# A four-layer graph network: the units' second projection as three 16-bit passes of split rows and weights

## The edit

The weights of the second projection are split into a 16-bit high part (ScalarE) and a low part (VectorE), in the space of the first projection's fp32 weights, while layer 0 runs. The relu of the normalized rows writes their 16-bit high part, and a new VectorE operation per unit, `rows_low`, writes the low part; both lie in the space of the fp32 rows. The two fp32 matmuls per unit become six 16-bit ones. In the 28 units of the main stretch the second projection moves from start + 5 to + 6 and the transposes of the unit rows from + 8 to + 9.

```diff
+        w2_hi = w_all[:, 512:768].bitcast(F16).rearrange("p (c d) -> p c d", c=C)
+        w2_lo = w_all[:, 768:1024].bitcast(F16).rearrange("p (c d) -> p c d", c=C)
...
         def ht_of(i):
-            return ht[i % 2] if i < FIRST_LATE else ht_late[i % 2]
+            rows = (ht[i % 2] if i < FIRST_LATE else ht_late[i % 2]).bitcast(F16)
+            return rows[:, 0:D], rows[:, D:2 * D]
...
+                if k == 16:
+                    dve.wait_ge(sem["w2_high"], 1)
+                    nc.vector.tensor_tensor(w2_lo, w[:, 2, :, :], w2_hi, ALU.subtract).then_inc(sem["w2_low"], 1)
...
+            def rows_low(i):
+                dve.wait_ge(sem["ht2_ready"], i + 1)
+                nc.vector.scalar_tensor_tensor(ht_of(i)[1], ps[:, bank_t(i), 0:D], 0.0, ht_of(i)[0],
+                                               ALU.max, ALU.subtract).then_inc(sem["ht2_low"], 1)
...
                 normalize2(i)
+                rows_low(i)
                 values2(i)
                 unit_rows(i)
...
                     unit_rows(late_at["project2"][n - 1])
+                if n in late_at["transposes2"]:
+                    rows_low(late_at["transposes2"][n])
...
+                if h == 28:
+                    act.wait_ge(sem["w1_low"], 1)
+                    nc.scalar.activation(w2_hi, w[:, 2, :, :], ACT.Copy).then_inc(sem["w2_high"], 1)
...
-                nc.scalar.activation(ht_of(i), ps[:, bank_t(i), 0:D], ACT.Relu).then_inc(sem["ht2_ready"], 1)
+                nc.scalar.activation(ht_of(i)[0], ps[:, bank_t(i), 0:D], ACT.Relu).then_inc(sem["ht2_ready"], 1)
...
             def project2(i, n=None):
-                pe.wait_ge(sem["ht2_ready"], i + 1)
+                pe.wait_ge(sem["ht2_low"], i + 1)
+                pe.wait_ge(sem["w2_low"], 1)
                 since(pe, sem["sumsq_ready"], i)
                 bank_free(n)
                 for c in range(C):
-                    last = nc.tensor.matmul(ps[:, bank_2(i), 0:D], ht_of(i)[:, c * P:(c + 1) * P], w[:, 2, c, :],
-                                            start=(c == 0), stop=(c == C - 1))
+                    high, low = (rows[:, c * P:(c + 1) * P] for rows in ht_of(i))
+                    nc.tensor.matmul(ps[:, bank_2(i), 0:D], high, w2_hi[:, c, :], start=(c == 0), stop=False)
+                    nc.tensor.matmul(ps[:, bank_2(i), 0:D], high, w2_lo[:, c, :], start=False, stop=False)
+                    last = nc.tensor.matmul(ps[:, bank_2(i), 0:D], low, w2_hi[:, c, :], start=False, stop=(c == C - 1))
                 last.then_inc(sem["o2_done"], 1)
...
-                    if T == starts[i] + 8:
+                    if T == starts[i] + 9:
                         transposes_n(i)
                     if T == starts[i] + 3:
                         transposes2(i)
-                    if T == starts[i] + 5:
+                    if T == starts[i] + 6:
                         project2(i)
```

More of the change, by code:

```diff
@@ L26 @@
 EDGE_BITS = 63.0
-SEMS = """w_loaded w12_loaded b_loaded bias_loaded wmax_part wmax_all p2_clamped p2_masked p2_inv thr_step scaled_w wsc_ready
+SEMS = """w2_high w2_low ht2_low w_loaded w12_loaded b_loaded bias_loaded wmax_part wmax_all p2_clamped p2_masked p2_inv thr_step scaled_w wsc_ready
 w1_high w1_low ident_zero ident_f ident_8 ones_set half_set one_set
@@ L1184, in bank_free @@
                 if n is not None:
-                    for kind, done in (("project1", "relu1"), ("transposes2", "ht2_ready"),
+                    for kind, done in (("project1", "relu1"), ("transposes2", "ht2_low"),
                                        ("project2", "val2_ready"), ("transposes_n", "hnt_ready")):
@@ L1205, in transposes2 @@
                 pe.wait_ge(sem["xn2_ready"], i + 1)
-                since(pe, sem["ht2_ready"], i)
+                since(pe, sem["ht2_low"], i)
                 bank_free(n)
```

## What the kernel has to compute

```python
h = relu(layernorm(x)); x = x + A @ (h @ W0 + b0) / deg[:, None]            # layer 0
h = relu(layernorm(x)); x = x + relu(adj_norm @ (h @ W1))                   # layer 1
h = relu(layernorm(x)); y = h @ W2                                          # layer 2: the second projection
hn = y / max(norm(y), 1e-8)
x = x + softmax(hn @ hn.T + log(adj + 1e-8)) @ y + bias2
h = relu(layernorm(x)); x = x + (inc @ h) / rowsum(inc)                     # layer 3, inc from adj
```

## Where the time went without the edit

| what | before |
|---|---|
| time, median of 3 runs (lowest to highest) | 1422.64 us (1419.63 to 1424.21) |
| profiled execution: its own time / its span | 1418.98 us / 1417.2 us |
| PE busy | 1364.5 us (96%) |
| DVE busy / ACT busy / POOL busy | 832.6 (59%) / 532.8 (38%) / 123.1 us (9%) |
| chain that ended last: PE / DVE | 82% / 11% |
| PE waits for DVE ahead of the normalized rows' transposes, 366 to 603 us | 7.5 us in 28 times, longest 0.6 us |

### Profiler output for the unedited kernel

The page is one execution under the profiler, slowest core; times in us unless marked ns, Lnnn a source line. Parts: engine busy times, 40 slices in busy tenths (PEclk is TensorE's granted clock), DMA queues, the critical chain, the costliest instruction groups (busy, mean ns, idle before and its releaser), DMA issues.

```text
span 1417.2 us, 26045 instructions
## 1 busy us (share of the span) xinstructions
PE 1364.5 (96%) x10144; PEld 1023.0 (72%) x10144; DVE 832.6 (59%) x1699; ACT 532.8 (38%) x1218; POOL 123.1 (9%) x193
## 2 busy tenths in 40 slices
PE   3899999989999999999999999999999999999999
PEld 2688888854555555567777777777777777888887
DVE  4888988867333443467667767767777877000000
ACT  2586544635222222244444544544545544000000
POOL 1000000023222222210000000000000000000000
PEclk9999999999999999999999999999999999999999
DMA  9999999710111110100110110110101003223221
GB/s 253 281 279 280 397 374 382 277 64 15 60 60 47 58 60 1 60 23 17 33 42 24 31 31 24 31 41 28 31 24 38 24 23 112 84 81 94 83 86 31
DMA packets 52745, 141.15 MB, mean 100 GB/s; under 512 B 7568, under 2 KB 16784, under 8 KB 52624
## 3 DMA queue, kind: packets, MB, share of 16 engines
q1 hardware_dynamic: 50224, 137.39, 30.5%
q10 hardware_dynamic: 2400, 2.10, 0.4%
HBM read 118.49 MB, written 20.97 MB: 98 GB/s over the span
## 4 chain that ended last, share of the span: by engine, by line
PE 82%; DVE 11%; issue 2%; ACT 2%; POOL 2%; DMA 1%; SPq 0%; DVEq 0%; ACTq 0%; POOLq 0%
PE ps L1256 15%; PE ps L1257 15%; PE ps L1269 12%; PE ps L1124 7%; PE ps L1123 7%; PE ps L1161 5%; PE ps L1162 5%; PE ps L1286 4%; PE ps L1315 3%; PE ps L1305 3%; PE ps L1217 2%; DVE ring L586 2%; DMA acc<-in_adj 1%; POOL small L492 1%; PE ps L1209 1%
## 5 line engine op out<-in xcount | busy, mean ns | idle before, releaser
L1123 PE MATMUL ps<-val_hi,ring 128*128 128x257 f16 x1024 | 226.2, 273 | 0.0
L1124 PE MATMUL ps<-val_lo,ring 128*128 128x256 f16 x1024 | 226.2, 273 | 0.0
L1257 PE MATMUL ps<-acc,ring 128*128 128x256 f16 x1024 | 225.8, 273 | 0.0
L1256 PE MATMUL ps<-acc,ring 128*128 128x256 f16 x1024 | 225.8, 271 | 0.0
L1269 PE MATMUL ps<-hnt 128*128 128x512 f16 x864 | 211.0, 381 | 0.0
L1161 PE MATMUL ps<-ring,acc 128*128 128x512 fp8e4 x512 | 195.1, 381 | 3.7 <-DVE acc L720 3.6
L1162 PE MATMUL ps<-ring,acc 128*128 128x512 fp8e4 x512 | 195.1, 381 | 0.0
L586 DVE STREAM_TRANSPOSE ring<-acc 128x1024 uint8<-128x1024 uint8 x128 | 151.3, 1218 | 23.3 <-DMA acc<-in_adj 23.1
L1256 PE MATMUL ps<-val_hi,hs 128*128 128x257 f16 x576 | 157.3, 273 | 2.7 <-DVE hs L823 2.7
L1286 PE MATMUL ps<-val_hi,hs 128*128 128x257 f16 x576 | 157.2, 273 | 0.0
L1257 PE MATMUL ps<-val_lo,hs 128*128 128x256 f16 x576 | 157.0, 273 | 0.0
(11 more groups left out here) (150 smaller groups left out, 2071.8 us busy)
## 6 DMA issues: line engine op xcount, KB each, us to landing
acc<-in_adj SPq DMA_DIRECT2D x256, 256.0 KB, 7.8
ring<-at_dram SPq DMA_DIRECT2D x56, 512.0 KB, 3.9
at_dram<-ring SPq DMA_DIRECT2D x32, 512.0 KB, 9.1
ring<-at_dram SPq DMA_DIRECT2D x64, 256.0 KB, 2.9
xs<-in_x SPq DMA_DIRECT2D x16, 256.0 KB, 11.0
out<-xs ACTq DMA_DIRECT2D x14, 128.0 KB, 3.9
out<-xs SPq DMA_DIRECT2D x14, 128.0 KB, 2.9
w_all<-in_L_gnn_weight SPq DMA_DIRECT2D x2, 256.0 KB, 12.2
```

What stands on the lines that cost most here:

```text
L1123: nc.tensor.matmul(ps[:, k % 8, 0:D + 1], lhs, val_hi0[:, t, 0:D + 1], start=(t == 0), stop=False)
L1124: last = nc.tensor.matmul(ps[:, k % 8, 0:D], lhs, val_lo0[:, t, :], start=False, stop=(t == NB - 1))
L1256: nc.tensor.matmul(ps[:, bank, 0:n], lhs, hi[:, t, 0:n], start=start, stop=False)
L1257: return nc.tensor.matmul(ps[:, bank, 0:D], lhs, lo[:, t, :], start=False, stop=stop)
```

## Expected

The prediction took TensorE to bound the stretch interleaved with the aggregation (366 to 603 us). Its terms, 5.3 + 3.4 + 1 - 6 - 0.8 = +3 us, gave 1425.5 us, range 1419 to 1432.

## On the chip

The edit cost 0.55% of the run time.

| what | before | after |
|---|---|---|
| time, median of 6 runs (lowest to highest) | 1422.34 us (1419.63 to 1424.21) | 1430.47 us (1426.38 to 1431.45) |
| ratio, 95% interval | | 1.0055 (1.0038 to 1.0072) |
| span of the profiled execution | 1417.2 us | 1426.9 us |

The account below looks back on a forecast made before the run.

Parts of the forecast that it names:

- The step on the saving: Second projection on TensorE: six 16-bit passes take 0.65 us instead of 0.86, saving 6 us over 28 units.
- The step on the usual and the short gaps: TensorE waits before normalized rows' transposes: 0.23 us more at starts 7 steps apart, 0.86 us in four 6-step gaps.
- The step that failed: Main stretch, both later places: 23 units lose 0.23 us each, 5.3 us; four short gaps lose 3.4 us.
- The late units and all behind them: Four late units after the main stretch: 1 us charged for VectorE, 0.8 us saved by the shorter projection.
- The charge for VectorE: Late steps, where VectorE is nearly the limit: one added VectorE operation a unit, charged 1 us.
- the forecast 2.9: Whole kernel: net loss from all terms, 5.3 + 3.4 + 1 - 6 - 0.8, which the prediction rounded to +3 us.

## Looking back

### Why the prediction was right in direction and short in size

**Main cause.** The change made the kernel slower because it moved two operations one step later, not because of what it computes. With the second projection and the transposes of the unit rows put back in their old places the new kernel took 1415.6 us, 0.38% less than the kernel before; the old fp32 kernel with only these two moved took 1434.46 us, 0.91% more. There TensorE's waits ahead of the normalized rows' transposes rose from 7.5 to 19.8 us, to the same sum as in the changed kernel; some 1.7 us more of that kernel's time were a lower clock behind one of its waits. So the split gains and the move loses more.

**The step on the saving held.** Three passes were forecast to take 0.65 us instead of 0.86 a unit, 6 us over 28 units. The changed kernel's projection took 0.65 us, and with the old places the stretch of the 28 units became 5.8 us shorter.

**The step on the usual and the short gaps held.** TensorE was forecast to lose 0.23 us where starts lie 7 steps apart, since the next normalization stands on VectorE behind the low part of the unit rows, and 0.86 us in the four gaps of 6 steps. Fourteen waits rose from 0.16 to 0.39 us and the four short ones from 0.39 to 1.25. With only the transposes of the unit rows late, all waits together were 15.2 us, 7.7 more than before, and that kernel took 1423.27 us.

**The step that failed: all other units were counted as usual, so the moved work was priced at 8.7 us and cost 12.3.** The prediction followed one chain, from the late transposes of the unit rows over their low part to the next normalization. The second projection was moved too, and from it another chain runs over the unit rows and the next tile's residual to the same normalization. In nine units it is the one that ends last:

- Behind four group boundaries VectorE must also make the group's low part (1.28 us) between the unit rows and the residual. There TensorE already waited 0.59 us, which the trace of before shows; with a step of aggregation fewer over the chain it waited 1.45, the whole 0.86 us more, not 0.23: 2.5 us more than forecast. With the projection back in its place and only the transposes late, these four waits are 0.59 us again.
- In five units GpSimd's identity additions run just then. Two VectorE operations of the chain take 0.35 us longer beside them (0.49 and 0.63 us, elsewhere 0.35 and 0.42), and the reciprocal root behind them starts later. These units wait 0.61 us instead of 0.16, 1.1 us more than forecast in all; with only the transposes late they wait 0.39, like the others.

**Two smaller terms.** At one more group boundary TensorE waits ahead of the first projection, 2.64 us instead of 1.78; it was not in the sum, and with only the transposes late it is 1.78. The late units and all behind them were forecast at +0.2 us (1 for VectorE, 0.8 saved) and came to +1.1 in the profile. The charge for VectorE fits: a new wait of 0.43 us for the low part of the rows, and a later one, ahead of the transposes of a block of the scores, that grows from 0.91 to 1.44 us, make 0.96. Not in the sum was a new wait of 0.69 us of the first late unit for the last group's low part; with the projection in its old place it is gone. The whole of this last part differed by 2.5 us among the six profiles, so its +1.1 is rough.

The forecast was 1425.5 us, just inside no change, in a range of 1419 to 1432, with no change likelier (0.52) than slower (0.38); measured were 1430.47 us, near the upper end of the range and a loss clear of noise (0.38 to 0.72%). The missed terms, 2.5 + 1.1 + 0.9 + 0.9 = 5.4 us on the forecast 2.9, give 8.3, against 7.8 by the ratio. So the time lies in the range because the range was wide enough for a chain that the sum did not hold.

**Not asked by the prediction: whether the move was needed.** It took the two later places as given. In the changed kernel the low part of the rows ends 1.31 us after the transposes start (462.33 to 463.64), and the old place, two aggregation steps and the transposes themselves later, asks for it after 2.0 us. The kernel with the old places never waits for it ahead of the second projection in the 28 units. The kernel before had the durations for this: there the relu ends 0.86 us after these transposes start (457.89 to 458.75), and a similar VectorE operation takes 0.42 us.

### What to carry to other kernels

When a change shortens an operation and also moves it, price the two apart: work that a busy engine does while a chain runs on other engines covers that chain, and one step less of cover costs up to a whole step (here 0.86 us) where the engine already waits for the chain. Follow the chain from every operation that is moved, and look at each kind of iteration (short gap, group boundary, a neighbour on another engine), because the average wait hides that four of 28 wait almost four times as long as the usual one (1.45 against 0.39 us). Before giving a new operation more room, compare when it will be ready in the old place with when it is wanted there.

### What the runs showed of the hardware

**Behind one wait of 2.64 us TensorE's clock halved for some microseconds in two profiles of three.** In the old kernel with the two places moved, TensorE waits 2.64 us for a group's low part and goes on at 579.35 us. The stretch that follows, by windows (us, busy time of each engine, granted clock third from the end), and its timeline:

```profile
579.00:586.00 7.00, 6.26 (x26) 2.97 (x27) 2.22 (x7) 1.24 (x3) 1.27 (x2) 0.76 0.01 2
```

```profile
579.35 0.28 PE L1199 MATMUL ps<-w_all,ring 128*128 128x256 f16 x1 [2.64 <-DVE ring L749]
...
582.10 0.63 PE L1162 MATMUL ps<-ring,acc 128*128 128x512 fp8e4 x1
582.52 0.63 PE L1161 MATMUL ps<-ring,acc 128*128 128x512 fp8e4 x1
...
583.86 0.38 PE L1162 MATMUL ps<-ring,acc 128*128 128x512 fp8e4 x1
584.07 0.38 PE L1161 MATMUL ps<-ring,acc 128*128 128x512 fp8e4 x1
```

Matmuls of 512 columns start 0.42 us apart, then 0.21 again: the lower level, 1.2 GHz, and back to 2.4. The granted clock of these 7 us is 0.76, so 24% of full speed is missing, 1.7 us (0.24 x 7). In the new kernel with only the projection late the same wait was followed by a clock of 0.84 over 571 to 582 us, 1.8 us (0.16 x 11). In the changed kernel the same wait of 2.64 us left it at 1.00 (572 to 584 us), and where the wait was 1.78 us it stayed at 1.00, in the kernel before and with the old places. What decides is not shown.

**Beside GpSimd some VectorE operations take longer, and others do not.** The changed kernel's timeline in one of the five units with identity additions:

```profile
381.28 1.74 POOL L466 TENSOR_TENSOR ring<-ring,ident 128x128 fp8e4<-128x128 fp8e4 x4
381.34 0.49 DVE L803 TENSOR_SCALAR hs<-hs,small 128x256 f32<-128x256 f32 x1 [0.44 <-POOL small L504]
...
381.76 0.63 DVE L768 TENSOR_TENSOR xs<-xs,misc 128x256 f32<-128x256 f32 x1
...
384.39 0.44 PE L1227 MATMUL ps<-ident_f,misc 128*128 128x128 f32 x2 [0.61 <-DVE misc L780]
```

The residual's addition takes 0.63 us here, as in all five such units, and 0.42 in the others; the unit rows take 0.49 instead of 0.35. The same place of the kernel before:

```profile
378.73 1.79 POOL L463 TENSOR_TENSOR ring<-ring,ident 128x128 fp8e4<-128x128 fp8e4 x4
378.80 0.50 DVE L791 TENSOR_SCALAR hs<-hs,small 128x256 f32<-128x256 f32 x1 [0.44 <-POOL small L501]
...
379.82 0.42 DVE L762 TENSOR_TENSOR xs<-xs,misc 128x256 f32<-128x256 f32 x1 [0.53 <-ACT misc L1022]
```

There the unit rows take 0.50 us as well, but the addition, which waits for ScalarE first, takes its usual 0.42 although the four GpSimd instructions still run by the trace, whose times for GpSimd are rough. The Trainium skill's page "SBUF — State Buffer", section "SBUF: two separate sides", says that a VectorE operation with two inputs in SBUF and a GpSimd operation that reads SBUF lock each other out for a whole instruction. The trace agrees in part: in the changed kernel the addition, with its two SBUF inputs, is 0.21 us longer, less than one of the four GpSimd instructions (1.74 / 4 = 0.44 us); in the kernel before it is not longer. Why the two differ stays open.
